# One fused graph network and mixture-of-experts kernel: per-graph experts on column halves, and another cut of the tokens into chunks

## The chip, the cores and the metric

The kernel runs on one core of one Trainium2 chip. Its engines are TensorE (PE in the profile), VectorE (DVE), ScalarE (ACT), GpSimd (POOL) and SyncE (SP), which here only issues DMAs. The metric is the device time of one execution in microseconds. The kernel before took 1437.38 us (median of 3 runs, 1434.12 to 1442.22).

## The reference

Input are 128 graphs of 64 nodes with 256 features, so 8192 tokens, and a 64x64 adjacency matrix for each graph. Four steps follow, each added to its input:

```python
x = x + _L0_gnn_ref(_layernorm(x, axis=-1), adj, nodemask, L0_gnn_Wqk, L0_gnn_Wv)
x = x + _L0_ffn_ref(_layernorm(x, axis=-1), L0_ffn_wg, L0_ffn_bg, L0_ffn_w1, L0_ffn_w3, L0_ffn_w2)
x = x + _L1_gnn_ref(_layernorm(x, axis=-1), adj, L1_gnn_W1, L1_gnn_b1, L1_gnn_W2, L1_gnn_b2, L1_gnn_W3, L1_gnn_b3)
x = x + _L1_ffn_ref(_layernorm(x, axis=-1), L1_ffn_Wg, L1_ffn_bg, L1_ffn_We, L1_ffn_be)
```

The first is an attention-like graph layer: `w = q . (adj @ k)`, a softmax over the nodes of the graph, and that weight times `v`. The second is a mixture of 8 experts with two experts for each token:

```python
for e in range(E):
    h = jax.nn.gelu(xt @ w1[e], approximate=False) * (xt @ w3[e])
    out = out + comb[:, e:e + 1] * (h @ w2[e])
```

The third is three graph convolutions, `adj @ (x @ W) + b`, with relu after the first two. The fourth picks one of 16 experts for a whole graph, from the mean over its nodes:

```python
scores = jax.nn.softmax(jnp.mean(x, axis=1) @ Wg + bg, axis=-1)
idx = jnp.argmax(scores, axis=-1)
gate = jnp.take_along_axis(scores, idx[:, None], axis=-1)
W_sel = We[idx]
b_sel = be[idx]
y = jnp.einsum('bsd,bdo->bso', x, W_sel) + b_sel[:, None, :]
return gate[:, :, None] * y
```

## The kernel before

128 tokens make a tile (two graphs), four tiles a group; there are 64 tiles and 16 groups. The order on each engine is written out by hand, engine by engine, and semaphores join the engines. Each engine works strictly in the order of its own program. There are three phases.

Phase A (to about 242 us) runs over the 16 groups: the first graph layer, and the routing of the tokens. Routing is done in four chunks of `CHUNK_G = (3, 4, 5, 4)` groups. When a chunk is routed, GpSimd copies each token's normalized row to two places in `xs_dram`, sorted by expert, with indirect DMAs (`scatter`, L608, two for each tile; `UNITS` says how many tiles in which step, `TILES_BEFORE_LOAD` how many before the load of each expert's weights).

Phase F (about 242 to 962 us) runs over 135 items, each 128 sorted rows of one expert. It walks the experts twice. The first run takes the `FI` = 49 full tiles that the first two chunks (`FIRST = 2`, `FG` = 7 groups) are sure to hold; it waits for `all_scattered(FG)` and for the first tables (`tabled`). The second run takes the other 86 items and waits for all scatters. DVE computes the tables of the second run (`items(1)`) and the places of the results (`y_slots`) between its items. GpSimd loads each expert's weights (`prepare`) when the expert two before it is done.

Phase C (about 962 us to the end) runs over the groups again. `stage_c` of group g holds, on TensorE: adjacency product (L1171) and weight product (L1185) of layer 0, transposes of the normalized x3 of group g-1 (L1195), the same two products of layer 1, the logits of the gate (L1202), adjacency product of layer 2, the first half of its weight product, the gate spread over the rows (L1209), the second half, and the expert products of group g-1 (L1223). DVE adds the bias (`add_bias`, L1729), gathers x2 from two expert results and the residual (`add_x2`, L1628), takes statistics (L1267, L1273), sums the nodes (L1749), computes the gate (L1763 to L1775), takes it from PSUM (`take_gate`, L1783 and L1784), adds x3 (`add_x3`, L1736), and ends the group (`finish`, L1791 and L1797). ScalarE copies from PSUM (L917, L931), applies relu (L922) and normalizes (L897). GpSimd gathers the expert results (`gather_y`, L720, 8 for each group), gathers the rows of `be` (`gather_be`, L729, 4), and computes the reciprocal root of the variance for x2 (`norm2`) and for x3 (`rsqrt`), L579 to L585.

In the expert products the two graphs of a tile share one matmul output of 128 rows: `n3z` holds x3 transposed, with zeros in the columns of the other graph, and all 16 experts lie in SBUF as `we_sb`, loaded once during phase F. TensorE reads the expert's number into a register ahead of each graph.

Of the kernel before, what the change touches and what calls it, by code (L numbers as in the profile page):

```python
# [30 lines left out]
P = 128  # L31
# [3 lines left out]
GT = 4  # L35
# [7 lines left out]
CHUNK_G = (3, 4, 5, 4)  # L43
# [61 lines left out]
def program(nc, x, adjT, maskT, wqkT, wv, wvT, wg0, bg0, w1, w3, w2, gw, gb, wg1, bg1, we, be, const, out):  # L105
    ctx = ExitStack()
    with ctx:
# [73 lines left out]
        n3z = c(GT * KD * 2 * P, "p (j k g n) -> p j k g n", j=GT, k=KD, g=2)  # L181
        we_at = c.at
        we_sb = c(E1 * KD * D)
# [62 lines left out]
        hrelu, n3 = xg[:, 0], xg[:, 1]  # L246
        slot_now = sb("slot_now", [P, 2, GT * 2], I32)
# [99 lines left out]
        we_in = sem("we_in")  # L347
        n3z_zeroed = sem("n3z_zeroed")
        x2_in = [sem(f"x2_in{s}") for s in range(2)]
# [23 lines left out]
        n3z_ready = sem("n3z_ready")  # L373
# [18 lines left out]
        UNITS = (3, 3, 3, 3, 4, 4, 4, 4, 0)  # L392
        TILES_BEFORE_LOAD = (8, 4, 4, 4, 0, 0)
        ROUTE_AT = (4, 8, 13)
# [9 lines left out]
        def _(sp):  # L404
# [116 lines left out]
            for g in range(GROUPS - XS, GROUPS):  # L521
                sp.wait_ge(x1_n1_out[g % XS], 32 * (g // XS + 1))
            for par in range(2):
                load_c(At(0, par))
                load_adj_c(At(0, par))

            def load_we(h, par):

                e = 2 * h + par - (FI + 5)
                sp.dma_start(we_sb[:, ds(e * (KD * D), KD * D)].rearrange("p (k n) -> p k n", k=KD),  # L530
                             we[ds(e, 1), :, :].rearrange("e (k p) n -> p (e k) n", p=P)).then_inc(we_in, 16)

            def stage_f_we(h, par):
                stage_f(h, par)
                load_we(h, par)

            looped(sp, FI + 5, FI + 5 + E1, stage_f_we)
            looped(sp, FI + 5 + E1, ITEMS - 1, stage_f)
# [9 lines left out]
            def stage_c(nxt2, nxt, prev):  # L548
                def body(h, par):
# [4 lines left out]
                    if prev:  # L554
                        store_out(At(h, par, -1))
                return body

            straight(0, 1, stage_c(True, False, False))
            straight(1, 4, stage_c(True, True, True))
            looped(sp, 4, GROUPS - 2, stage_c(True, True, True))  # L560
            straight(GROUPS - 2, GROUPS - 1, stage_c(False, True, True))
            straight(GROUPS - 1, GROUPS + 1, stage_c(False, False, True))
# [6 lines left out]
        def _(pool):  # L569
# [89 lines left out]
            for g in range(GROUPS):  # L659
# [12 lines left out]
                for u in range(now):  # L672
                    if unit == 0:
                        rsqrt_x(g + 2)
                        pool.wait_ge(routed, 1)
                    elif unit == CHUNK_T0[1]:
                        rsqrt_x(g + 2)
                        pool.wait_ge(routed, 2)
                    elif u == 2 and unit > CHUNK_T0[1] + 2 and g + 2 < GROUPS:
                        rsqrt_x(g + 2)  # L680
                    elif u == 2 and 2 < unit < CHUNK_T0[1]:
                        rsqrt_x(g + 2)
                    scatter(unit // GT, unit % GT)
                    unit += 1
                if not now and g + 2 < GROUPS:
                    rsqrt_x(g + 2)
# [67 lines left out]
            pool.memset(n3z.rearrange("p j k g n -> p (j k g n)"), 0.0).then_inc(n3z_zeroed, 1)  # L754
# [1156 lines left out]
```

## Time and profile before

| | before |
|---|---|
| runs | 1437.38, 1434.12, 1442.22 us |
| profiled execution | 1435.88 us |
| its span | 1434.2 us |
| TensorE busy | 1314.6 us (92%) |
| DVE, ACT, POOL busy | 794.6 (55%), 526.2 (37%), 634.1 us (44%) |
| mean granted TensorE clock | 0.969 |
| moved by DMA | 192.79 MB, 134 GB/s over the span |

The time of the profiled execution is 1.7 us above the span, which runs from the first to the last instruction. The busy share of TensorE is near its full value in phases F and C and lower in phase A. The granted clock is a share of full speed: 1.00 is 2.4 GHz, 0.50 is 1.2 GHz.

### The profile page before, as it was taken

The numbers are of one execution on the slowest core, as the hardware profiler recorded it, in microseconds if no ns is written. First come the engines' busy times: TensorE is split into PE (matmuls) and PEld (weight loads), VectorE is DVE, ScalarE is ACT, GpSimd is POOL, SyncE is SP. The second block draws the span as 40 slices with busy tenths as digits, with TensorE's granted clock in tenths as the row PEclk, the third lists the DMA queues.
The fourth block names the chain that finished last, engine by engine and source line by source line (L and its number), as shares of the span: only waits on it lengthen the run. The fifth ranks groups of instructions, "written<-read, shape, count | busy, mean of one in ns | idle before, by whom it ended". The sixth has DMA issues, their size and how long they took to land.

```text
span 1434.2 us, 28149 instructions
## 1 busy us (share of the span) xinstructions
PE 1314.6 (92%) x7190; PEld 1065.7 (74%) x7191; DVE 794.6 (55%) x2202; ACT 526.2 (37%) x1116; POOL 634.1 (44%) x777
## 2 busy tenths in 40 slices
PE   7989986997899939999999999976999999999996
PEld 4555544886788838889888888865777877777774
DVE  2688877567444414444444444443666666666664
ACT  4656544531232312332333323323433433443441
POOL 3645685455443773302320330034646646555522
PEclk9999998999999969999999999998999999999998
DMA  9657564455554648544432431122334433333312
GB/s 291 188 175 223 174 220 161 155 181 168 168 173 143 213 153 248 150 137 138 143 99 95 143 99 53 55 72 70 103 83 106 116 86 106 106 95 87 111 33 59
DMA packets 151089, 192.79 MB, mean 134 GB/s; under 512 B 31360, under 2 KB 124288, under 8 KB 151040
## 3 DMA queue, kind: packets, MB, share of 16 engines
q0 software_dynamic: 41728, 100.69, 24.5%
q1 hardware_dynamic: 109312, 91.53, 20.7%
q8 instruction: 21, 0.34, 0.1%
q14 instruction: 28, 0.23, 0.1%
HBM read 129.64 MB, written 62.52 MB: 134 GB/s over the span
## 4 chain that ended last, share of the span: by engine, by line
PE 52%; POOL 4%; issue 3%; DVE 2%; ACT 2%; DMA 1%; DVEq 0%; ACTq 0%; POOLq 0%; SPq 0%
PE bank L1095 25%; PE bank L1185 11%; PE bank L1223 6%; PE bank L1171 5%; PE bank L1119 3%; POOL work L729 2%; PE bank L1087 1%; POOL work L720 1%; ACT work L897 1%; PE bank L1195 1%; ACT xg L922 1%; DVE work L1729 1%; POOL rstd L581 1%; DMA work<-xs_dram 0%; PE bank L1209 0%
## 5 line engine op out<-in xcount | busy, mean ns | idle before, releaser
L861 ACT ACTIVATE hsT_hi<-bank 128x512 fp32r<-128x512 f32 x135 | 80.7, 598 | 375.6 <-PE bank L1119 375.6
L1653 DVE TENSOR_TENSOR work<-bank,work 128x512 f32<-128x512 f32 x135 | 93.3, 691 | 179.7 <-PE bank L1095 89.8
L1095 PE MATMUL bank<-w_hi,xsT_hi 128*128 x540 | 182.9, 420 | 0.0
L1185 PE MATMUL bank<-gw_sb,work 128*128 128x256 f32 x768 | 180.7, 386 | 0.9 <-ACT work L917 0.9
L1095 PE MATMUL bank<-w_lo,xsT_hi 128*128 x540 | 171.5, 400 | 0.0
L1095 PE MATMUL bank<-w_hi,xsT_lo 128*128 x540 | 169.0, 394 | 0.0
L632 POOL DMA_DIRECT2D w_hi<-in_w x48 | 35.6, 756 | 295.9 <-PE bank L1095 293.9
L1185 PEld LDWEIGHTS bank<-gw_sb,work 128*128 128x128 f32 x768 | 141.5, 191 | 18.9 <-ACT work L917 1.1
L720 POOL DMA_INDIRECT work<-ys_dram,slot_now x128 | 125.1, 977 | 47.8 <-issue 34.1
L608 POOL DMA_INDIRECT xs_dram<-xg,slot_now x128 | 126.2, 986 | 39.0 <-issue 33.1
L1223 PE MATMUL bank<-work 128*128 x512 | 137.4, 402 | 4.1 <-issue 2.7
L729 POOL DMA_INDIRECT work<-in_be,expert x64 | 68.4, 1069 | 153.3 <-DVE expert L1784 138.7
L1646 DVE TENSOR_TENSOR hsT_lo<-bank,hsT_hi 128x512 fp32r<-128x512 f32 x135 | 93.4, 692 | 76.5 <-ACT hsT_hi L861 75.6
L639 POOL TENSOR_TENSOR w_lo<-work,w_hi 128x1024 fp32r<-128x1024 f32 x48 | 113.6, 2385 | 36.3 <-issue 35.2
L1005 PE MATMUL bank<-work 128*128 128x512 f32 x256 | 126.5, 618 | 0.4 <-issue 0.4
L1223 PEld LDWEIGHTS bank<-work 128*128 128x128 f32 x512 | 89.4, 192 | 49.4 <-issue 40.8
L1095 PEld LDWEIGHTS bank<-w_hi,xsT_lo 128*128 128x128 f32 x540 | 103.0, 191 | 24.4
L1729 DVE TENSOR_TENSOR work<-bank,gb_sb 128x512 f32<-128x512 f32 x96 | 66.3, 690 | 98.9 <-PE bank L1185 98.9
L1095 PEld LDWEIGHTS bank<-w_lo,xsT_hi 128*128 128x128 f32 x540 | 103.2, 191 | 23.7
L856 ACT ACTIVATE work<-bank 128x512 f32<-128x512 f32 x135 | 80.7, 598 | 95.7 <-PE bank L1095 95.7
L1659 DVE COPY work<-bank 128x256 f32<-128x256 f32 x135 | 57.3, 425 | 97.2 <-PE bank L1095 97.2
L1095 PEld LDWEIGHTS bank<-w_hi,hsT_hi 128*128 128x128 f32 x540 | 83.2, 191 | 26.4 <-issue 16.2
(186 smaller groups left out, 2336.1 us busy)
## 6 DMA issues: line engine op xcount, KB each, us to landing
work<-in_w POOLq DMA_DIRECT2D x48, 512.0 KB, 4.9
w_hi<-in_w POOLq DMA_DIRECT2D x48, 512.0 KB, 5.7
work<-xs_dram SPq DMA_DIRECT2D x135, 128.0 KB, 2.1
ys_dram<-work SPq DMA_DIRECT2D x135, 128.0 KB, 1.7
work<-in_x SPq DMA_DIRECT2D x16, 512.0 KB, 5.2
x_dram<-work SPq DMA_DIRECT2D x16, 512.0 KB, 3.0
n_dram<-work SPq DMA_DIRECT2D x16, 512.0 KB, 3.7
xg<-n_dram POOLq DMA_DIRECT2D x16, 512.0 KB, 4.7
```

What stands on the lines that cost most here:

```text
L608: pool.indirect_dma_start(xs_dram, IndirectOffsetOnAxis(ap=at, axis=0), xg[:, q % 2, j], None).then_inc(scattered[q % 2], 16)
L639: pool.tensor_tensor(in_ring(w_lo, w, slot), w_raw[w], in_ring(w_hi, w, slot).bitcast(F32), ALU.subtract).then_inc(lo_done, 1)
L720: pool.indirect_dma_start(yg[:, g.slot, j, c], None, ys_dram, IndirectOffsetOnAxis(ap=at, axis=0)).then_inc(yg_in[g.slot], 16)
L729: pool.indirect_dma_start(beg[:, j], None, be, IndirectOffsetOnAxis(ap=expert[:, g.slot, j:j + 1].bitcast(U32), axis=0)).then_inc(beg_in[g ...
L856: act.activation(g_sb[:, i.slot], bank[2 + i.slot][:, :], ACT.Gelu).then_inc(gelu_done, 1)
L861: act.activation(hsT_hi[:, i.slot], bank[0][:, :], ACT.Copy).then_inc(hsT_hi_ready, 1)
L1005: mm = pe.matmul(bank[2 + t % 3][:, :], xnT[:, t % GT, k], zvw[:, k, 0:2 * D], start=(k == 0), stop=(k == KD - 1))
L1095: mm = pe.matmul(to, a[:, k * P:(k + 1) * P], w[:, ds(w_columns + k * n, n)], start=(a is hi and w is w_hi and k == 0), stop=(a is lo and ...
L1185: mm = pe.matmul(bank[2 + pair][:, j * D:(j + 1) * D], hT[:, 2 * pair + j, k], gw_sb[:, layer, k], start=(k == 0), stop=(k == KD - 1))
L1223: mm = pe.matmul(bank[6 + pair][:, j * D:(j + 1) * D], n3z[:, 2 * pair + j, k, b], we_sb[:, ds(e * (KD * D) + k * D, D)], start=(b == 0 an ...
L1646: dve.tensor_tensor(hsT_lo[:, i.slot], bank[0][:, :], hsT_hi[:, i.slot].bitcast(F32), ALU.subtract).then_inc(hsT_ready, 1)
L1653: dve.tensor_tensor(h_sb[:, i.slot], bank[4 + i.slot][:, :], g_sb[:, i.slot], ALU.mult).then_inc(h_done, 1)
```

## The change

Phase C. An expert product is now computed for each graph alone: 64 stationary columns of `n3T` (no zeros), and output rows 0 to 63 or 64 to 127 of the bank, which are the two column halves of TensorE's array. The experts are no longer all in SBUF; SyncE reads the eight numbers of a group and loads the eight matrices (256 KB each) into one of two slots of `we_sb`, after `take_gate`. The expert products and `finish` move one stage later: in stage g they belong to group g-2, and an 18th stage follows where there were 17. On TensorE they stand after the logits and after the spread of the gate. The residual x1 is loaded into a buffer of its own, `x1_sb`, as soon as that is free, not into x2. On DVE `add_x2` and its statistics come earlier, and `finish` stands ahead of `add_x3`. On GpSimd `norm2` comes ahead of `gather_be`.

Phases A and F. The chunks are 3, 5, 4, 4 groups, so that the first run of phase F has 57 items and waits for 8 groups; the tables of the second run are computed in two pieces, and the tables after them come an item later.

```diff
-CHUNK_G = (3, 4, 5, 4)
+CHUNK_G = (3, 5, 4, 4)
...
-        UNITS = (3, 3, 3, 3, 4, 4, 4, 4, 0)
-        TILES_BEFORE_LOAD = (8, 4, 4, 4, 0, 0)
-        ROUTE_AT = (4, 8, 13)
+        UNITS = (3, 3, 2, 2, 2, 5, 5, 5, 5)
+        TILES_BEFORE_LOAD = (8, 4, 2, 2, 0, 0)
+        ROUTE_AT = (4, 9, 13)
...
             def load_c(g):
-                wait(sp, x3_done, g.n - 1)
-                sp.dma_start(x2[:, g.slot], tokens4(x1_dram, g.n)).then_inc(x2_in[g.slot], 16)
+                wait(sp, half_sum, g.n)
+                sp.dma_start(x1_sb[:, :, :], tokens4(x1_dram, g.n)).then_inc(x1_in, 16)
...
+            def load_we(g):
+                sp.wait_ge(expert_ready, g.n + 1)
+                sp.sem_inc(sp_held, 1)
+                wait(sp, out_mm, 2 * (g.n - 1))
+                sp.sem_inc(sp_held, 1)
+                for j in range(GT):
+                    for b in range(2):
+                        e = sp.value_load(expert[b * NODES:b * NODES + 1, g.slot, j:j + 1], min_val=0, max_val=E1 - 1)
+                        sp.dma_start(we_sb[:, g.slot, j, b], we[ds(e, 1), :, :].rearrange("e (k p) n -> p (e k) n", p=P)
+                                     ).then_inc(we_in[g.slot], 16)
...
                     if nxt2:
                         gather_y(At(h, par, 2))
+                    if nxt:
+                        norm2(At(h, par, 1))
                     if prev:
                         gather_be(At(h, par, -1))
-                    if nxt:
-                        norm2(At(h, par, 1))
...
             def graph_expert(g, pair):
 
-                pe.wait_ge(expert_ready, g.n + 1)
+                pe.wait_ge(we_in[g.slot], 16 * 2 * GT * (g.used + 1))
+                pe.wait_ge(n3T_ready, 2 * g.n + pair + 1)
                 wait(pe, ysum_done, 2 * (g.n - 1) + pair + 1)
-                pe.sem_inc(pe_held, 1)
                 for j in range(2):
-                    for b in range(2):
-                        e = pe.value_load(expert[b * NODES:b * NODES + 1, g.slot, 2 * pair + j:2 * pair + j + 1],
-                                          min_val=0, max_val=E1 - 1)
-                        for k in range(KD):
-                            mm = pe.matmul(bank[6 + pair][:, j * D:(j + 1) * D], n3z[:, 2 * pair + j, k, b],
-                                           we_sb[:, ds(e * (KD * D) + k * D, D)],
-                                           start=(b == 0 and k == 0), stop=(b == 1 and k == KD - 1))
+                    for k in range(KD):
+                        for b in range(2):
+                            rows = slice(b * NODES, (b + 1) * NODES)
+                            mm = pe.matmul(bank[6 + pair][rows, j * D:(j + 1) * D],
+                                           n3T[:, g.slot, 2 * pair + j, k, rows], we_sb[:, g.slot, 2 * pair + j, b, k],
+                                           start=(k == 0), stop=(k == KD - 1))
                 mm.then_inc(out_mm, 1)
...
-            items(1)
+            items_load(1)
             straight(15, 16, stage_f(True, True, True))
+            items_row(1)
+            straight(16, 17, stage_f(True, True, True))
             y_offsets()
```

TensorE in phase C, one stage of the loop before, from the transposes on (in the names, `work` is the large SBUF area that holds most tiles, `xg` the buffer of relu's result and of the normalized x3):

```order
L1195 MATMUL bank<-cst,xg 128x128 x8
L1171 MATMUL bank<-work,xg 128x128 x8
L1185 MATMUL bank<-gw_sb,work 128x256 x8
L1202 MATMUL bank<-wg_sb,m_T 8x16 x2
L1171 MATMUL bank<-work,xg 128x128 x8
L1185 MATMUL bank<-gw_sb,work 128x256 x4
L1209 MATMUL bank<-spread,cst 128x8
L1185 MATMUL bank<-gw_sb,work 128x256 x4
L1220 TENSOR_LOAD expert
L1220 ISA x2
L1223 ISA
L1223 MATMUL bank<-work 128x256
```

The same stage of TensorE now:

```order
L1191 MATMUL bank<-cst,xg 128x128 x8
L1167 MATMUL bank<-work,xg 128x128 x8
L1181 MATMUL bank<-gw_sb,work 128x256 x8
L1198 MATMUL bank<-wg_sb,m_T 8x16 x2
L1218 MATMUL bank<-work 64x256 x8
L1167 MATMUL bank<-work,xg 128x128 x8
L1181 MATMUL bank<-gw_sb,work 128x256 x4
L1205 MATMUL bank<-spread,cst 128x8
L1218 MATMUL bank<-work 64x256 x8
L1181 MATMUL bank<-gw_sb,work 128x256 x4
```

The expert matmuls (L1223, now L1218) have moved from the end of the stage to two places inside it, and the register loads ahead of them are gone; the stage now ends with the weight product.

DVE before, from `take_gate` to the end of a stage:

```order
L1783 COPY gate<-bank 128x4
L1784 CAST expert<-bank 128x4
L1729 TENSOR_TENSOR work<-bank,gb_sb 128x512 x2
L1267 BN_STATS st<-work 128x6 x4
L1273 BN_AGGR mv<-st 128x2 x4
L1736 TENSOR_TENSOR work<-work 128x1024
L1267 BN_STATS st<-work 128x6 x4
L1273 BN_AGGR mv<-st 128x2 x4
L1791 TENSOR_TENSOR work<-bank,work 128x512 x2
L1797 SCALAR_TENSOR_TENSOR work<-work,gate 128x256 x4
```

DVE now, from the last bias addition to the end of a stage:

```order
L1735 TENSOR_TENSOR work<-bank,gb_sb 128x512 x2
L1787 COPY gate<-bank 128x4
L1788 CAST expert<-bank 128x4
L1795 TENSOR_TENSOR work<-bank,work 128x512 x2
L1801 SCALAR_TENSOR_TENSOR work<-work,gate 128x256 x4
L1742 TENSOR_TENSOR work<-work 128x1024
L1264 BN_STATS st<-work 128x6 x4
L1270 BN_AGGR mv<-st 128x2 x4
```

`take_gate` now stands behind the last bias addition, the statistics of x2 have left this place, and `finish` (L1791 and L1797, now L1795 and L1801) stands ahead of `add_x3` (L1742).

GpSimd before, one stage from the gathers of the expert results on:

```order
L720 DMA work<-ys_dram,slot_now 128x256 x8
L729 DMA work<-in_be,expert 128x256 x4
L579 TENSOR_TENSOR ve<-mv,cst 128x4
L580 REGISTER_ALU
L581 TENSOR_TENSOR rstd<-ve,cst 128x4
L583 TENSOR_TENSOR shift<-mv,rstd 128x4
```

GpSimd now:

```order
L721 DMA work<-ys_dram,slot_now 128x256 x8
L585 TENSOR_TENSOR ve<-mv,cst 128x4
L586 REGISTER_ALU
L587 TENSOR_TENSOR rstd<-ve,cst 128x4
L589 TENSOR_TENSOR shift<-mv,rstd 128x4
L590 REGISTER_ALU
L591 TENSOR_TENSOR shift<-shift,cst 128x4
L730 DMA work<-in_be,expert 128x256 x4
```

The gathers of `be` (L729, now L730) have moved behind the root for x2; the root for x3 follows them in both.

## Rows read from the trace of the kernel before

**Rows 1.** By stretch: busy us (count) of PE, PEld, DVE, ACT, POOL; then PEclk, DMA

```profile
240.00:250.00 10.00, 2.96 (x10) 2.28 (x11) 7.56 (x30) 2.60 (x6) 3.54 (x9) 0.50 0.48 157
...
1200.00:1300.00 100.00, 98.07 (x515) 77.26 (x514) 66.87 (x194) 37.84 (x83) 55.58 (x75) 1.00 0.38 95
```

**Rows 2.** the chain of waits in phase C: start us, us, what

```profile
977.84 3.78 PE bank L1171 x16
...
1220.40 1.87 PE bank L1171 x16
...
1384.29 2.05 PE bank L1171 x16
```

**Rows 3.** The timeline of one period in phase C: start us, us, engine, line

```profile
1209.61 1.99 PE L1185 MATMUL bank<-gw_sb,work 128*128 128x256 f32 x8
...
1209.98 0.15 DVE L1784 CAST expert<-bank 128x4 int32<-128x4 f32 x1
...
1211.04 0.94 POOL L729 DMA_INDIRECT work<-in_be,expert  x1 [7.34 <-DVE expert L1784]
...
1211.64 0.69 DVE L1729 TENSOR_TENSOR work<-bank,gb_sb 128x512 f32<-128x512 f32 x1 [0.90 <-PE bank L1185]
...
1214.13 1.19 DVE L1736 TENSOR_TENSOR work<-work 128x1024 f32<-128x1024 f32 x1
...
1214.79 1.35 POOL L729 DMA_INDIRECT work<-in_be,expert  x1 [0.30 <-issue]
1215.35 1.40 DVE L1267 BATCH_NORM_STATS2 st<-work 128x6 f32<-128x256 f32 x4
...
1216.94 0.38 DVE L1273 BATCH_NORM_AGGREGATE mv<-st 128x2 f32<-128x6 f32 x4 [0.19 <-DVE st L1267]
...
1218.01 0.20 POOL L579 TENSOR_TENSOR ve<-mv,cst 128x4 f32<-128x4 f32 x1
...
1219.64 0.20 POOL L585 TENSOR_TENSOR shift<-shift,cst 128x4 f32<-128x4 f32 x1
...
1219.93 1.29 DVE L1791 TENSOR_TENSOR work<-bank,work 128x512 f32<-128x512 f32 x2 [2.61 <-DMA work<-in_be,expert]
...
1220.24 2.03 PE L1171 MATMUL bank<-work 128*128 128x128 f32 x16
...
1221.25 1.67 DVE L1797 SCALAR_TENSOR_TENSOR work<-work,gate 128x256 f32<-128x256 f32 x4
...
1222.11 3.68 PE L1185 MATMUL bank<-gw_sb,work 128*128 128x256 f32 x16
...
1222.80 2.06 ACT L897 ACTIVATE xg<-work,shift,rstd 128x256 f32<-128x256 f32 x4
...
1225.62 1.04 PE L1195 MATMUL bank<-cst,xg 128*128 128x128 f32 x8
...
1236.82 2.00 PE L1185 MATMUL bank<-gw_sb,work 128*128 128x256 f32 x8
```

**Rows 4.** instructions by line in phase C: xcount | busy us, mean ns

```profile
L1223 PEld LDWEIGHTS bank<-work 128*128 128x128 f32 x512 | 89.4, 192 | 49.4 <-issue 40.8
...
L1202 PEld LDWEIGHTS bank<-wg_sb,m_T 128*8 128x8 f32 x64 | 2.4, 87 | 8.0 <-issue 5.0 <-DVE m_T L1749 3.0
```

**Rows 5.** the timeline at the first transposes of phase C

```profile
1005.70 1.09 PE L1195 MATMUL bank<-cst,xg 128*128 128x128 f32 x8
```

**Rows 6.** timeline of GpSimd and TensorE, scatters and first sorted rows

```profile
177.86 0.18 POOL L601 COPY slot_now<-slot_i 128x8 int32<-128x8 int32 x1
...
232.98 0.96 POOL L608 DMA_INDIRECT xs_dram<-xg,slot_now  x1 [0.30 <-issue]
...
242.54 0.69 PE L1087 MATMUL bank<-cst,work 128*128 128x128 f32 x2
...
466.61 2.19 POOL L632 DMA_DIRECT2D w_hi<-in_w  x3 [14.25 <-PE bank L1095]
...
533.03 0.69 PE L1087 MATMUL bank<-cst,work 128*128 128x128 f32 x2 [22.89 <-DMA work<-xs_dram]
```

More of the change, by code:

```diff
@@ L345, in program @@
         ys_out = [sem(f"ys_out{s}") for s in range(2)]
-        we_in = sem("we_in")
-        n3z_zeroed = sem("n3z_zeroed")
-        x2_in = [sem(f"x2_in{s}") for s in range(2)]
+        we_in = [sem(f"we_in{s}") for s in range(2)]
+        x1_in = sem("x1_in")
         adjc_in = [sem(f"adjc_in{s}") for s in range(2)]
@@ L671, in _ @@
                 now = UNITS[g - SCATTER_FROM] if g >= SCATTER_FROM else 0
-                for u in range(now):
-                    if unit == 0:
+                first = unit
+                for unit in range(first, first + now):
+                    if unit == first + (0 if first in CHUNK_T0 else 2) and g + 2 < GROUPS:
                         rsqrt_x(g + 2)
[L675 to L682, printed above, removed]
+                    if unit in CHUNK_T0:
+                        pool.wait_ge(routed, CHUNK_T0.index(unit) + 1)
                     scatter(unit // GT, unit % GT)
-                    unit += 1
-                if not now and g + 2 < GROUPS:
+                unit = first + now
+                if g + 2 < GROUPS and now <= (0 if first in CHUNK_T0 else 2):
                     rsqrt_x(g + 2)
@@ L1191, in n3_transposes @@
                     pe.wait_ge(n3_done, g.n + 1)
-                    wait(pe, n3z_ready, 2 * g.n - 2 + pair + 1)
+                    wait(pe, n3T_ready, 2 * g.n - 2 + pair + 1)
                     for j in range(2):
@@ L1534, in y_slots, with items_load @@
                     dve.tensor_copy(y_slot.rearrange("p t c -> p (t c)"), y_at[:, 0]).then_inc(y_placed, 1)
-            def items(part):
+            def items_load(part):
                 n, at = PART_ITEMS[part], part * FI
@@ L1545, in items, with items_row @@
                                        ALU.min, ALU.add))
+                step(dve.tensor_scalar(n_used[:, :], n_end[0:1, :], float(at + 1), None, ALU.add))
+                step(dve.tensor_tensor(n_used[:, :], n_used[:, :], const_of(f"last{part}", 1), ALU.max))
+                step(dve.tensor_scalar(used_at[:, part * E0:(part + 1) * E0], n_used[:, :],
+                                       float(1 + at + PART_ITEMS[part]), None, ALU.min))
+            def items_row(part):
+                n, at = PART_ITEMS[part], part * FI
+                past = tile_e[:, 0:n, :]
+                count = tile_f[:, 0:n]
                 step(dve.tensor_tensor(past, past, jump[0:1, :].unsqueeze(1).to_broadcast([1, n, E0]), ALU.mult))
@@ L1550, in items @@
                     step(dve.tensor_scalar(count, count, taken[0:1, 0:1], None, ALU.add))
-                step(dve.tensor_scalar(row_of[:, at:at + n], count, float(P), None, ALU.mult))
-                step(dve.tensor_scalar(n_used[:, :], n_end[0:1, :], float(at + 1), None, ALU.add))
-                step(dve.tensor_tensor(n_used[:, :], n_used[:, :], const_of(f"last{part}", 1), ALU.max))
-                dve.tensor_scalar(used_at[:, part * E0:(part + 1) * E0], n_used[:, :], float(1 + at + PART_ITEMS[part]),
-                                  None, ALU.min).then_inc(tabled, 1)
+                dve.tensor_scalar(row_of[:, at:at + n], count, float(P), None, ALU.mult).then_inc(tabled, 1)
             route = [Route(part) for part in range(CHUNKS)]
@@ L1592, in _ @@
                 if g == ROUTE_AT[1] + 4:
-                    items(0)
+                    items_load(0)
+                    items_row(0)
                 dot_w(GT * g)
```

130 lines of the change are left out of this document (62 added, 68 removed).

## The prediction, made before the run

> **What bounds the kernel now.** I read the busy share by stretch first, then the chain of waits, then one group of the last phase row by row. The reader is to see in [rows 1] that TensorE is busy 98 of 100 us in the last phase (C), and in [rows 2] that the chain there runs over TensorE and comes back to the adjacency product of the next group every (1384.29 - 1220.40) / 6 = 27.32 us. In [rows 3], one period, TensorE goes from the end of the third layer (1209.61 + 1.99 = 1211.60, called E) through the expert products to the next adjacency product at 1220.24 (the chain of [rows 2] counts it from 1220.40, where the records before it end): 8.6 us for 32 records. Then come adjacency and weight product, 5.4 us, up to the transposes of the previous group at 1225.62, and 13.2 us from there to the next E (1236.82 + 2.00 = 1238.82). 8.6 + 5.4 + 13.2 = 27.2. TensorE is the bound, but only just: the transposes need the normalized x3 of the group before, and ScalarE hands that over at 1222.80 + 2.06 = 1224.86, only 0.8 us ahead. This chain (add x3, statistics, GpSimd's reciprocal root, ScalarE's normalization) is hidden by the expert products. [Rows 6] show the other hole: 22.89 us of TensorE waiting for sorted rows in phase F.
>
> **Part 1, experts on column halves.** Taken away: half of the output columns of each expert matmul, the zero padding, and TensorE's eight register loads a group. The count of matmuls stays 16 (32 records). At the old spacing of 3.68 us for 16 records [rows 3] they would cost 7.4 us where the old 8.6 include the register loads; 7.0 to 8.6 is the upper bound. If the two halves run side by side, the streams cost half, 3.5. Between them the weight loads set the pace: 87 ns for a load of 8 columns, 192 ns for 128 [rows 4], so by straight line about 136 ns for 64; 32 x 136 = 4.35, and I take 4.5 us.
> The Trainium skill bears on this. Its page "TensorE: Matmul & The Clock Gate", Part 3, gives 2.38x for three column tiles side by side; by it the 32 records cost about 3.5 us and the total would be some 14 us lower than mine. Its page "TensorEngine Tiling (Array Packing)", Key Properties, says against it that changing the tiling mode drains TensorE; this happens four times a group here, and no row of mine prices it.
>
> **What the move does to x3.** The expert products of group g-2 now stand inside the stage, so between E and the transposes only 5.4 us of TensorE work are left. At the same time the chain from E to the transposes grows. From [rows 3]: bias add of the last pair 0.73 (to 1212.33); the two small gate copies 0.2; then finish, which has moved ahead of add x3: 1219.93 to 1221.25 + 1.67 = 2.99. GpSimd's gather of be now waits for that finish (beg has one buffer, and finish of g-2 now runs after E); from release to first gather 0.91 (1210.13 to 1211.04); four gathers 5.10 (to 1214.79 + 1.35). x3 and its statistics take 1.2 + 2.0 (1214.13 to 1217.32) and lie beside the gathers; the reciprocal root stands behind them on GpSimd, 1.83 (1218.01 to 1219.84). ScalarE 2.06, hand-over to TensorE 0.2. Sum 0.73 + 0.2 + 2.99 + 0.91 + 5.10 + 1.83 + 2.06 + 0.2 = 14.0 us. Minus 5.4 of cover, TensorE sits idle 8.6 us in each period.
> Two smaller terms. The granted clock: [rows 1] show 0.50 in 240 to 250 us, where TensorE worked 2.96 of 10 us, and the first 16 adjacency records after the long wait at 977.84 took 3.78 us against 2.03 [rows 2, 3]. With 8.6 us idle each time I charge 2.0 us (transposes and first adjacency product at half clock); bounds 0 and 3.2. And exp of the gate now waits behind the statistics of x2 on DVE, which holds ScalarE's copy: 0.3.
> New period: 14.0 + 13.2 + 4.5 + 2.0 + 0.3 = 34.0 us against 27.3.
> What is late behind the waits: ScalarE is in order, so relu and copies stand behind the normalization, and DVE's bias add finds DVE free by E + 7.2; neither ends after the transposes. The gather of y for the next group starts after the reciprocal root and has a whole period. SyncE's eight weight loads (2 MB a group) start at E + 1 and are needed at about E + 21; I price them at nothing, but if they landed 3 us late, they would cost 3 us a group. The early residual load removes a wait that hides today: x2 is ready in time.
>
> **Sum of phase C.** Transposes of group 0 stand at 1005.70 [rows 5] in both kernels, since the chain of group 0 is the same. E1 = 1005.70 + 13.2 = 1018.9. There is no finish yet, so the chain is 14.0 - 3.0 = 11.0: transposes at 1029.9, E2 = 1029.9 + 13.2 + 4.5 + 2.0 = 1049.6. Thirteen periods on: E15 = 1049.6 + 442 = 1491.6. Before: 1384.29 - 0.2 + 18.6 = 1402.7 (the span from 1220.24 to 1238.82 added). Difference +88.9. Tail: 31.5 us after E15 before (to the span's end). Now the transposes come at 14.0 instead of about 8.5 (+5.5), the last gather of be waits for a finish that itself waits for expert products and for the gate (+6), and the last group's experts wait for their loads (+3): +14.5, bounds 5 and 25.
>
> **Part 2, chunks.** The run of full tiles (49 items before, 57 now) may start when 8 groups are scattered instead of 7. The second chunk is routed one group later. GpSimd took 56.1 us for 16 tiles (177.86 to 232.98 + 0.96, [rows 6]); five root calculations of some 2.05 in it leave 11.4 for four tiles. Now 20 tiles and four roots: 57 + 8 = 65 us from about 190.7 on (12.8 later, nearly one group of this phase; 242.54 / 16 = 15.2 is the mean), so to 256; with landing and load, TensorE's first rows come near 263 instead of 242.54. About 5 of these 21 us were idle before too ([rows 1], 240 to 250). Start +16 (10 to 20).
> The hole: before, 466.61 (expert 5 done) to 533.03 is 66.4 us of loads, 16 tiles of scatter and the first row load; TensorE had 43.5 us of items in it, 9 of 4.84. The same chain now has more cover: by the reference's own routing, experts 6 and 7 have 13 full tiles left in the first run instead of 11, so 11 x 4.84 = 53.2 and a hole of 13.2: -9.7. Tables in two pieces: -1.6, an estimate (half of a stall of 3.2; 0 to -3.2). Sum +4.7.
>
> **Total.** 1434.2 + 4.7 + 88.9 + 14.5 = 1542.3 span; outside the span 1.7 (1435.88 - 1434.2), so 1544. The profiled run stands 1.5 below the median 1437.38, less than the runs differ.
>
> **Rivals.**
> A: the column halves do not overlap, or the loads of experts arrive late: experts 7.0 instead of 4.5, 14 x 2.5 = +35: 1579. For it: fp32 records and a weight load ahead of each. Against: the two halves alternate by address.
> B: the clock stays up: 14 x 2.0 less, 1516. For it: each idle stretch is only 8.6 us; against it, [rows 1] at 240.
> C, the other side: the chain over x3 is not exposed, because GpSimd or DVE take it up earlier than I read. Then TensorE is the bound at 13.2 + 5.4 + 4.5 = 23.1 us: 13 x -4.2 = -55, about -4 before that, tail +10, chunks +5: 1391. It decides once the chain from E is under 5.4 + 4.2 = 9.6 us; I find 14.0 by the program's order, so little speaks for it.
> D: the chunks do the opposite of what I sum (start +4, hole gone): -22: 1520 with the rest as forecast.
> E: the x3 chain is exposed by 4 us only (gathers overlap) and the clock holds: period 27.4 + small, about 1460.
>
> **How the numbers follow.** Forecast 45%, A 22%, B 15%, D 5%, C 7%, E 6%. Predicted 1544. The range 1492 to 1588 holds forecast, A, B and D. Its ends: experts 3.5 and no clock loss against 7.0 and full loss. A difference of 0.5% (7 us) is what a measurement of this kernel can tell from none. Faster 0.07 (C), within 0.02, slower 0.91.
>
> **What would show it.** In the new profile: TensorE idle about 8 us in each period just ahead of the transposes, released by ScalarE's normalization; period 34; granted clock under 1 in phase C; GpSimd's be gathers starting right after finish's last instruction; expert records spaced 0.14 us. For part 2: first sorted rows on TensorE near 263 us, the hole 13 us. Wrong if TensorE is over 95% busy in phase C, if the wait ahead of the transposes is under 3 us, or if the weights' loads release the expert products.

## The result, and the profile after

The changed kernel takes 1532.12 us (median of 4 runs, 1530.18 to 1532.95) against 1435.75 us; ratio 1.065, 95% interval 1.063 to 1.068. It is slower, by 96 us. The prediction said 1544, range 1492 to 1588.

From the page of the changed kernel, its span, busy time by engine and the rows by slice:

```profile
span 1529.7 us, 28220 instructions
...
PE 1269.9 (83%) x7190; PEld 1038.4 (68%) x7191; DVE 792.9 (52%) x2186; ACT 526.9 (34%) x1084; POOL 635.9 (42%) x776
...
PE   7989984898899978999999999586777766777743
...
PEclk9999996999999998999999999798888988889876
```

The last third of the span is phase C. TensorE is busy six to seven tenths of it where [rows 1] have 98 of 100 us, and the granted clock is no longer full. The waits of TensorE from 900 us to the end (us in total, times, longest) name who it waits for:

```profile
PE bank L1191 <- ACT xg L897: 135.9, 16, 13.8
PE bank L1167 <- ACT work L897: 17.0, 1, 17.0
PE bank L1218 <- DMA work<-in_we: 15.0, 1, 15.0
```

The first row is new: 16 waits of the transposes (L1191) for ScalarE's normalization of x3 (L897), 8.5 us each. The second, the entry into phase C, stands in the kernel before too (16.7 us). The third is the tail. One period of the timeline shows what the transposes wait for; it answers to [rows 3]:

```profile
1217.50 1.99 PE L1181 MATMUL bank<-gw_sb,work 128*128 128x256 f32 x8
1219.33 1.95 PE L1167 MATMUL bank<-work 128*128 128x128 f32 x16
1219.53 0.69 DVE L1735 TENSOR_TENSOR work<-bank,gb_sb 128x512 f32<-128x512 f32 x1 [3.42 <-PE bank L1181]
...
1220.20 0.15 DVE L1788 CAST expert<-bank 128x4 int32<-128x4 f32 x1
...
1221.11 3.68 PE L1181 MATMUL bank<-gw_sb,work 128*128 128x256 f32 x16
...
1221.58 1.67 DVE L1801 SCALAR_TENSOR_TENSOR work<-work,gate 128x256 f32<-128x256 f32 x4
...
1223.36 1.22 DVE L1742 TENSOR_TENSOR work<-work 128x1024 f32<-128x1024 f32 x1
1224.07 1.42 POOL L730 DMA_INDIRECT work<-in_be,expert  x1 [10.09 <-DVE work L1801]
...
1228.29 1.09 POOL L730 DMA_INDIRECT work<-in_be,expert  x1 [0.30 <-issue]
...
1229.41 0.40 POOL L585 TENSOR_TENSOR ve<-mv,cst 128x4 f32<-128x4 f32 x1
...
1231.60 2.07 ACT L897 ACTIVATE xg<-work,shift,rstd 128x256 f32<-128x256 f32 x4 [9.69 <-POOL shift L591]
...
1233.80 1.96 PE L1191 MATMUL bank<-cst,xg 128*128 128x128 f32 x8 [9.01 <-ACT xg L897]
...
1235.56 3.57 PE L1167 MATMUL bank<-work,xg 128*128 128x128 f32 x16
```

Read it downwards. The third layer ends at 1217.50 + 1.99 = 1219.49 (E). VectorE adds the bias, copies the gate, and does finish of the group before the last until 1223.25. That releases GpSimd's gathers of be (10.09 us of idle time end there), which end at 1229.38. Only then comes the root of x3, then ScalarE, and the transposes at 1233.80, 14.3 us after E. TensorE had 5.4 us of work in that time. Its next records (a record is one matmul as the profile lists it; a float32 product makes two) run slow: 1.96 us for the transposes and 3.57 us for the adjacency product, 1.04 and 2.15 us in the kernel before at the same count.

Below, "E to T" is from the end of the third layer to the next transposes, and "T to E" the rest of the period, both means over groups 3 to 13 read from the timelines. Before, they are 14.1 and 13.3 us (period 27.4); after, 14.2 and 18.4 (period 32.6). So E to T did not get shorter, although 8.6 us of products left it: a wait took their place. The products came on top in T to E.

### The profile page after: what moved, and what is told of

It reads as the page before. It is cut to its first block, busy times and chain, and to the rows that moved or that the text cites. A ratio compares the mean times of both kernels' runs of the same rounds, so it can differ in the third digit from the quotient of the medians.

```text
span 1529.7 us, 28220 instructions
## 1 busy us (share of the span) xinstructions
PE 1269.9 (83%) x7190; PEld 1038.4 (68%) x7191; DVE 792.9 (52%) x2186; ACT 526.9 (34%) x1084; POOL 635.9 (42%) x776
## 4 chain that ended last, share of the span: by engine, by line
PE 44%; POOL 7%; DVE 4%; issue 4%; ACT 2%; DMA 1%; SPq 1%; DVEq 0%; POOLq 0%; ACTq 0%
PE bank L1091 21%; PE bank L1181 8%; PE bank L1167 5%; POOL work L730 4%; PE bank L1218 4%; PE bank L1115 2%; PE bank L1191 2%; ACT xg L897 2%; DVE work L1801 2%; POOL rstd L587 1%; DVE work L1795 1%; PE bank L1083 1%; POOL work L721 1%; DMA work<-in_we 0%; DMA work<-xs_dram 0%
## 5 line engine op out<-in xcount | busy, mean ns | idle before, releaser
L730 POOL DMA_INDIRECT work<-in_be,expert x64 | 69.0, 1078 | 192.1 <-DVE work L1801 161.8
L1191 PE MATMUL bank<-cst,xg 128*128 128x128 f32 x128 | 30.6, 417 | 135.9 <-ACT xg L897 135.9
L1191 PEld LDWEIGHTS bank<-cst,xg 128*128 128x128 f32 x128 | 24.4, 218 | 142.3 <-issue 110.8
L1091 PEld LDWEIGHTS bank<-w_hi,xsT_hi 128*128 128x128 f32 x540 | 92.7, 192 | 11.4
```

Source lines behind the costliest of these rows:

```text
L730: pool.indirect_dma_start(beg[:, j], None, be, IndirectOffsetOnAxis(ap=expert[:, g.slot, j:j + 1].bitcast(U32), axis=0)).then_inc(beg_in[g ...
L1091: mm = pe.matmul(to, a[:, k * P:(k + 1) * P], w[:, ds(w_columns + k * n, n)], start=(a is hi and w is w_hi and k == 0), stop=(a is lo and ...
L1191: mm = pe.transpose(bank[4 + pair][:, (j * KD + k) * P:(j * KD + k + 1) * P], n3[:, 2 * pair + j, k * P:(k + 1) * P], ident)
```

## Experiments

**The two parts apart.** The first kernel is the one before with the chunk part alone, the second the changed one with it taken back:

```diff
-CHUNK_G = (3, 4, 5, 4)
+CHUNK_G = (3, 5, 4, 4)
...
-        UNITS = (3, 3, 3, 3, 4, 4, 4, 4, 0)
-        TILES_BEFORE_LOAD = (8, 4, 4, 4, 0, 0)
-        ROUTE_AT = (4, 8, 13)
+        UNITS = (3, 3, 2, 2, 2, 5, 5, 5, 5)
+        TILES_BEFORE_LOAD = (8, 4, 2, 2, 0, 0)
+        ROUTE_AT = (4, 9, 13)
```

Expected of the chunk part alone:

> The kernel before with the chunk part alone (chunks of 3, 5, 4, 4 groups, tables in two pieces, scatter order, item counts); the last phase is that of before. Theory: the later start of the full tiles (+16 us) and the shorter hole (-9.7 us) and the tables (-1.6 us) nearly cancel: +4.7 us by the prediction, +6.5 us if the first adjacency product moves as it did in the changed kernel (984.35 against 977.84): 1440 to 1444 us, ratio 1.003 to 1.005. Rival: the start costs little and the hole alone counts: -5 to -10 us, ratio 0.993 to 0.996.

Measured: 1443.36 us against 1437.3, ratio 1.0036 (1.0018 to 1.0054), which is +5.2 us. Expected of the expert part alone:

> The changed kernel with the chunk part taken back, so the expert part and the early residual load alone. Theory: the two parts add up, and nearly all of the loss is here: 69.8 us up to the end of the last group's third layer and 19.2 us of tail, +89 us: 1525 us, ratio 1.062. Rival: the chunk part changes what the last phase finds, and the parts don't add up: then this is off 1525 by more than 3 us.

Measured: 1525.83 us, ratio 1.061 (1.058 to 1.064), which is +87 us by the ratio. The parts add up: 5 + 87 = 92 of the 94 to 96 us. Nearly all of the loss is the expert part.

**Take the gathers off the chain.** GpSimd does the root of x3 first:

```diff
-                    if prev:
-                        gather_be(At(h, par, -1))
                     if cur:
                         rsqrt(At(h, par).n, 0, mv2, mv4_done, ve2, ve4_done, rstd2, pow4_done, shift2, rstd4_done)
+                    if prev:
+                        gather_be(At(h, par, -1))
```

> The changed kernel with GpSimd's four gathers of the expert biases behind the reciprocal root of the group instead of ahead of it. Theory (the gathers are on the chain from the third layer to the transposes): finish ends 1223.25, root begins 1229.41, 6.2 us; without the gathers only x3 and its statistics lie between, some 3.3 us, so -2.9 us a group, period 29.5 instead of 32.4, 14 groups, -40 us: 1492 us. Rival (TensorE's wait comes from elsewhere, as a transfer or DVE's queue): no change within 3 us. Second rival: the gathers are only pushed onto the gather of y and the time comes back there: -10 to -20 us.

Measured: 1501.42 us, -31 us. E to T fell from 14.2 to 11.4, close to the 2.9 us a group expected. But T to E rose from 18.4 to 19.25. One period of its timeline on TensorE:

```profile
1190.11 1.97 PE L1191 MATMUL bank<-cst,xg 128*128 128x128 f32 x8 [6.07 <-ACT xg L897]
...
1191.87 3.62 PE L1167 MATMUL bank<-work,xg 128*128 128x128 f32 x16
```

The wait is shorter (6.07 us), yet the adjacency product is slow in every period (3.62 us), while in the changed kernel it was 3.4 to 3.6 us in about every second one and 2.4 to 2.7 in the others. Another 5 us went once, in the period after group 1 (33.7 instead of 28.6 us). There the experts of group 0 wait for their weights:

```profile
1045.01 3.68 PE L1218 MATMUL bank<-work 128*64 128x256 f32 x16 [5.54 <-DMA work<-in_we]
```

So the theory holds for the chain, but it expected 9 us more of gain than there was.

**Fill the wait.** 16 products whose results nobody reads, ahead of the transposes:

```diff
+                    if prev and cur:
...
+                        for i in range(16):
+                            pe.matmul(bank[5][:, 0:D], hT[:, i % 2, i // 2 % 2], gw_sb[:, 0, 0], start=True, stop=True)
                     if prev:
                         n3_transposes(gp)
```

> The changed kernel with 16 idle products (32 records of 256 columns, some 7.4 us) on TensorE in the 9 us wait ahead of the transposes, results unused. Theory (slow records behind the wait are the granted clock falling in the wait): transposes back at 1.04 us instead of 1.96 and the adjacency product at 2.15 us instead of up to 3.57, -1.5 us a group, -20 us: 1512 us. Rival (records behind the wait are slow for another reason): unchanged within 3 us, or slower where the filler runs past the hand-over.

Measured: 1516.26 us, -16 us (runs from 1508.69 to 1516.39). The same place in its timeline on TensorE:

```profile
1214.55 7.07 PE L1232 MATMUL bank<-gw_sb,work 128*128 128x256 f32 x32
1223.73 1.09 PE L1191 MATMUL bank<-cst,xg 128*128 128x128 f32 x8 [2.11 <-ACT xg L897]
1224.66 2.26 PE L1167 MATMUL bank<-work,xg 128*128 128x128 f32 x16
```

The stretch from 1200 to 1300 us (columns as in [rows 1]), first of the changed kernel, then of this one:

```profile
1200.00:1300.00 100.00, 71.86 (x432) 59.98 (x433) 53.37 (x150) 35.47 (x70) 48.97 (x65) 0.86 0.53 150
```

```profile
1200.00:1300.00 100.00, 93.85 (x576) 77.16 (x574) 57.26 (x170) 37.35 (x75) 50.01 (x69) 1.00 0.51 148
```

The granted clock is 1.00 instead of 0.86. E to T stays 14.2, T to E falls from 18.4 to 16.9 us. More work on TensorE made the kernel faster. The clock's share of the loss is 1.5 us a group. (The profile, and with it these means, is of the run at 1508.69 us, the shortest of the five.)

**Take finish off the chain too.** On top of the late gathers, all expert products stand ahead of the third adjacency product, and finish ahead of the third bias. Of the edit, the part on VectorE:

```diff
...
+                    if prev2:
+                        finish(gpp)
                     if cur:
                         add_bias(g, 2)
                     if prev:
                         take_gate(gp)
-                    if prev2:
-                        finish(gpp)
```

> As gather_late, and moreover both halves of the expert products ahead of the third adjacency product and finish ahead of the third bias addition, so that finish too is off the chain. Theory: 2.99 us less from the third layer to the transposes, 11.4 to 8.4 us. Of that 5.4 us are covered by TensorE's own work, so it idles only 3 us; the clock then holds as it does ahead of the first group's transposes (1.09 us after 8.05 us from E), and transposes to the next third layer go from 19.2 back to about 17: period 25.4 against 30.7, 14 x -5.2 = -73 us: 1428 us, about the kernel before. Rival (what finish takes is given back as a wait of the third layer for DVE): period 28 or more, 1465 us or more.

Measured: 1487.89 us. E to T is 8.2 us, as expected (8.4), and the transposes take 1.09 us. But T to E is 20.4 us on average instead of 17, so the theory missed. The period, 28.6 us, lies where the rival had put it, but its reason does not show: TensorE has no wait for VectorE in the third layer. TensorE's waits from 1100 to 1350 us:

```profile
PE bank L1191 <- ACT xg L897: 21.1, 8, 2.9
PE bank L1218 <- DMA work<-in_we: 17.4, 8, 4.0
```

The second row was absent inside the loop of the changed kernel. In one period (E at 1203.22 us):

```profile
1205.26 9.83 SPq L545 DMA_DIRECT2D work<-in_we  x8
...
1220.53 5.36 PE L1218 MATMUL bank<-work 128*64 128x256 f32 x32 [2.15 <-DMA work<-in_we]
```

The expert weights are eight loads that SyncE issues 1.23 us apart from E + 2. TensorE is at the experts 15.2 us after E and waits until 17.3. Once the x3 chain was shorter, the weight loads became a second wait, 2.0 us a period on average, beside the 2.4 us (21.1 us in all) that the x3 chain still costs. The rest of the 3.4 us by which T to E missed is slower records: these 32 took 5.36 us where 3.67 is the time at full clock, and the granted clock was 0.93 from 1200 to 1300 us.

**Are the column halves side by side?**

```diff
-                    for k in range(KD):
-                        for b in range(2):
+                    for b in range(2):
+                        for k in range(KD):
                             rows = slice(b * NODES, (b + 1) * NODES)
```

> The changed kernel with the expert products of one column half behind those of the other (inner loop over the two parts of the contraction) instead of alternating. Theory (the 117 ns a record come from the two halves running side by side, which wants neighbours on different halves): three of four neighbours... of eight records of a tile six have a neighbour on their own half, and the 3.76 us a group rise towards the 7.4 us of full-width records, +1.5 to +3.5 us a group, 1555 to 1580 us. Rival (117 ns is set by the smaller weight load, with no overlap): 3.76 us as before, 1532 us within 3.

Measured: 1531.96 us, no change. 16 records take 2.00 us, 1.95 in the changed kernel. So the low price doesn't need halves that alternate from product to product. A record with 64 columns of weights costs about half of one with 128 (117 against 230 ns, both with 256 columns moving), in either order. Whether the two halves run at the same time stays open: also "in turn" the half changes every four records, and no run used one half alone.

**Cheaper products at the old place.** The kernel before with column halves and fixed experts. The register loads stay, both of a tile ahead of its products:

```diff
+                    es = [pe.value_load(expert[b * NODES:b * NODES + 1, g.slot, 2 * pair + j:2 * pair + j + 1],
+                                        min_val=0, max_val=E1 - 1) for b in range(2)]
...
-                            mm = pe.matmul(bank[6 + pair][:, j * D:(j + 1) * D], n3z[:, 2 * pair + j, k, b],
-                                           we_sb[:, ds(e * (KD * D) + k * D, D)],
-                                           start=(b == 0 and k == 0), stop=(b == 1 and k == KD - 1))
+                            mm = pe.matmul(bank[6 + pair][rows, j * D:(j + 1) * D], n3z[:, 2 * pair + j, k, b, rows],
+                                           we_sb[:, (2 * j + b) * (KD * D) + k * D:(2 * j + b) * (KD * D) + (k + 1) * D],
+                                           start=(k == 0), stop=(k == KD - 1))
```

> The kernel before, with only the expert products turned into column halves at their old place at the end of the stage; it takes the weights of fixed experts, not of the chosen ones (the register loads stay), so its output isn't the reference's. Theory (x3's chain is hidden by only 0.8 us in the kernel before): E to transposes cannot fall under 13.3 us, so -0.7 us a period however cheap the products are: 15 x -0.7 = -10 us, 1427 us, with TensorE waiting 3 us ahead of the transposes. Rival (TensorE bounds the phase): products 8.6 to about 5 us, -3.6 us a period, 1383 us.

Measured: 1445.58 us, ratio 1.0059 (1.0039 to 1.0080), slower. Neither theory gave that. Its waits on TensorE from 1100 to 1350 us:

```profile
PE bank L1224 <- issue: 20.6, 36, 0.8
PE bank L1171 <- ACT work L897: 18.6, 9, 2.4
```

Two rows of its timeline, where TensorE runs slower:

```profile
1259.15 2.45 PE L1171 MATMUL bank<-work 128*128 128x128 f32 x16 [2.41 <-ACT work L897]
1261.39 4.93 PE L1185 MATMUL bank<-gw_sb,work 128*128 128x256 f32 x16
```

Two more things were under the 8.6 us of products: the register loads (L1224, 0.6 us for each 8 records), and the chain of x2 through GpSimd and ScalarE, for which the next adjacency product waits 2.1 us. The second is what holds the time. In the period from E at 1223.14 us, the products end 6.8 us after E, but the adjacency product begins at 8.6, as in the kernel before. There ScalarE hands over x2 with almost nothing to spare, at 1218.09 + 2.07 = 1220.16 for a product at 1220.24:

```profile
1218.09 2.07 ACT L897 ACTIVATE work<-work,shift,rstd 128x256 f32<-128x256 f32 x4 [9.82 <-POOL shift L585]
```

The chain of x3, which the theory took for the limit, never comes last here: no wait stands ahead of the transposes in these 250 us. E to T stays at 14.0 us or more. And with TensorE idle in small pieces, the granted clock is 0.97 from 1200 to 1300 us: the weight product takes 4.93 us instead of 3.68 where it is slow, and in about every second period E to T is 15.4 to 15.8 us. The mean period is 28.0 us instead of 27.4, which over 13 periods is the 8 us lost. The profiled E of its first group also came 5.6 us later, which belongs to the spread told of below.

**Late residual load.** The load of x1 as in the kernel before:

```diff
-                wait(sp, half_sum, g.n)
-                sp.dma_start(x1_sb[:, :, :], tokens4(x1_dram, g.n)).then_inc(x1_in, 16)
+                wait(sp, x3_done, g.n - 1)
+                sp.dma_start(x2[:, g.slot], tokens4(x1_dram, g.n)).then_inc(x2_in[g.slot], 16)
```

> The changed kernel with the residual x1 loaded as in the kernel before (straight into x2, once x3 of two groups earlier is done). Theory: the early load removes a wait that is hidden anyway, 0 within 3 us: 1532 us. Rival: SyncE waits for x3 ahead of the expert weights' loads, which then start 4.5 us later and release the expert products: up to +4 us a group, 1545 to 1590 us.

Measured: 1534.48 us (1530.05 to 1536.53) against 1532.12. The early load is worth nothing that can be measured.

**Cover the chain again.** Here x3 gets four buffers and be two, so that the expert products can cover the chain and finish can come a group later:

```diff
-        x3 = c(2 * GT * D, "p (s j n) -> p s j n", s=2, j=GT)
+        x3 = w_lo[:, 0:4 * GT * D].bitcast(F32).rearrange("p (s j n) -> p s j n", s=4, j=GT)
...
                     if cur:
                         times_w(g, 2, (1,))
+                    if prev2:
+                        graph_expert(gpp, 0)
+                        graph_expert(gpp, 1)
...
+                    if prev3:
+                        finish(gp3)
                     if cur:
                         add_bias(g, 2)
```

> The changed kernel with the chain over x3 shortened and covered again: expert products of group g-2 stand at the end of the stage, ahead of the next adjacency product (9.2 us of cover instead of 5.4); finish is one group later and ahead of the third bias addition (x3 in four buffers, be in two, in the memory of the weights that phase F no longer needs); the gathers of be run one stage later. Theory: the chain is 8.2 us as measured in finish_early, under the 9.2 us of cover, so TensorE never waits, its clock holds, and the weights, needed at E + 22 us, are there (they arrived at E + 16 to 17 in finish_early). Period 13.2 + 5.4 + 3.8 = 22.4 us against 32.4; E15 at 1027.4 + 14 x 22.5 = 1342, tail about 45: 1389 us. Rival: GpSimd, with 8 gathers of y, 4 of be and two roots, some 22.6 us a group, becomes the bound: period 24 to 25, 1410 to 1425 us.

Measured: 1407.23 us, ratio to the kernel before 0.980 (0.975 to 0.984): faster than both. The period is 8.94 + 14.73 = 23.7 us, 3.7 less than before, with the clock at 1.00. It was forecast at 22.4, and the whole at 1389 us, so this was 18 us too low: 12.5 us up to E15 and 6 us of tail (51.2 instead of 45). GpSimd, the rival's bound, releases no wait of TensorE. The difference in the period is one wait of TensorE, from 1100 to 1350 us:

```profile
PE bank L1183 <- ACT work L919: 14.0, 10, 1.6
```

The weight product of the third layer waits for ScalarE's copy (L919), which stands in order behind the exponential of the gate, and that behind VectorE's statistics of x2. The prediction had priced this wait at 0.3 us, and inside the changed kernel the expert products hide it. With four buffers the loops of ScalarE and VectorE are also written out; what that does by itself wasn't tried.

**The tail, and the chunks once more.**

> As covered, and the last group's eight weight loads are issued by SyncE and ScalarE, four each. Theory (the 15 us that the last experts wait are mostly the issuing of eight loads, 1.23 us each, one behind the other): 4.9 us less than covered. Rival (the transfers of 2 MB themselves take the time): 0 to -1 us.

Measured: 1406.76 us, no change that can be told. The test did not reach its question. Two waits of finish in the tail of that kernel, and the last of TensorE:

```profile
1372.60 1.29 DVE L1804 TENSOR_TENSOR work<-bank,w_hi 128x512 f32<-128x512 f32 x2 [5.29 <-DMA out<-work]
...
1390.25 1.29 DVE L1804 TENSOR_TENSOR work<-bank,w_hi 128x512 f32<-128x512 f32 x2 [14.51 <-DMA out<-work]
...
1391.09 6.40 PE L1228 MATMUL bank<-work 128*64 128x256 f32 x32 [12.65 <-DVE work L1804]
```

The four loads on each queue were issued in 4.3 to 4.4 us instead of 9.7 for eight, but the gate stands behind a finish that waits for the store of an earlier group, and the last products wait for the finish ahead of them. What eight loads in a row cost the tail stays open.

> As covered_tail, with the chunks of the kernel before (3, 4, 5, 4, tables in one piece). Theory (the chunk part alone costs 5.2 us, whatever the last phase): -5 us against covered_tail. Rival: 0 within 2 us.

Measured: 1408.26 us (1406.75 to 1412.32) against 1406.76. The -5 us did not come, and the rival (0 within 2 us) fits. The profiled E of the first group shows how little one profile can say here: it was 997.6, 1003.2, 1003.2 and 1005.8 us in the four kernels with the old chunks, and 998.7 to 1006.0 us in the nine with the new ones up to this point. That spread is wider than the effect. On the kernel before, with 12 and 17 runs, the +5.2 us is clear of noise (2.6 to 7.8). On the changed kernel the part costs 6 us (1532.1 against 1525.8), and here none, with four runs each. Why it differs stays open.

**One step too far.** Four waits of covered_tail taken away at once; the edit shows the two on VectorE:

```diff
+                    if prev3:
+                        finish(gp3)
                     if cur:
                         add_bias(g, 0)
...
-                    if nxt:
-                        stats_x2(g1)
                     if prev:
                         graph_gate(gp)
-                    if prev3:
-                        finish(gp3)
+                    if nxt:
+                        stats_x2(g1)
```

> As covered_tail, with four waits taken away that its trace shows: (1) the gate's steps stand ahead of the statistics of x2 on VectorE, so that the exponential no longer holds ScalarE's copies of the third adjacency product (1.4 us a group: transposes to the next third layer 14.7 us where the kernel before has 13.2); (2) finish stands first in the stage, behind the expert products, where VectorE is idle; (3) the output has two buffers, since in the tail finish waited for the store of the group before, which stood behind the weight loads on SyncE, and the last expert products waited for that finish (12.7 us); (4) in the tail the store is issued ahead of the weight loads. Theory: period 22.3 us instead of 23.64, 13 x -1.3 = -17 us; tail -5 us for the gate that no longer waits for a store and -3 us for the last expert products: 1382 us. Rival: GpSimd, with some 22.6 us of gathers and roots a group, becomes the bound: period 23.0 or more, 1392 us or more.

Measured: 1498.12 us, 91 us more than covered. The theory said 1382, the rival 1392 or more because GpSimd becomes the bound; neither named what happened. VectorE's longest waits from 1100 to 1350 us:

```profile
DVE work L1806 <- DMA w_hi<-in_be,expert: 68.7, 8, 10.3
```

The place in the timeline:

```profile
1210.07 0.95 POOL L734 DMA_INDIRECT w_hi<-in_be,expert  x1 [0.30 <-issue]
...
1215.17 1.09 PE L1203 MATMUL bank<-cst,xg 128*128 128x128 f32 x8 [1.70 <-ACT xg L901]
1216.43 1.29 DVE L1806 TENSOR_TENSOR work<-bank,w_hi 128x512 f32<-128x512 f32 x2 [8.06 <-DMA w_hi<-in_be,expert]
...
1220.77 3.78 PE L1179 MATMUL bank<-work,xg 128*128 128x128 f32 x16 [4.51 <-ACT xg L926]
```

I had counted when GpSimd issues the gathers of be, not when they land. The last one is issued by 1211.02, and finish starts at 1216.43, 5.4 us later. Since finish now stands first, the bias of the first layer, relu and the second adjacency product stand behind it: TensorE waits 4.5 us and its clock falls again (3.78 us for the adjacency product). The first edit, the gate ahead of the statistics, does work where no finish stands in the stage yet: T to E of group 1 is 13.1 us, and 14.8 in covered. What the edits are worth in the whole wasn't tried one by one, so it stays open.

## Why the prediction was right

- *The products.* Forecast 4.5 us a group, bounds 3.5 and 7.0; measured 3.76. The estimate by straight line from weight loads (136 ns) was too high: 16 weight loads of 64 columns (half a group) took 1.49 us, 93 ns each. The estimate of 3.5 us that the prediction put beside the page "TensorE: Matmul & The Clock Gate" of the Trainium skill, Part 3, was nearer. But it is 7.0 halved, and does not follow from the page's 2.38x for three tiles: 2.38 / 3 for each tile makes 1.59x for two, an estimate of 7.0 / 1.59 = 4.4 us. Whether tiles ran side by side no run here shows. The drain at a change of tiling mode (the Trainium skill, "TensorEngine Tiling (Array Packing)", Key Properties) cost too little to matter: 2 x 16 records with four changes take 2 x 1.87 = 3.74 us to the next record, and 32 in one block with two changes (finish_early, at 1248.14 us) take 3.60.
- *The chain over x3.* Forecast 14.0 us, measured 14.0 to 14.3, nearly step by step: bias to 1220.22, finish to 1223.25, gathers 1224.07 to 1229.38, root to 1231.48, ScalarE 2.07. That finish and the gathers are on it was shown by taking them off: -2.7 and then -3.2 us from E to T.
- *The clock.* Forecast 2.0, measured 1.5 us a group by filling the wait.
- *The exponential.* Forecast 0.3. In the changed kernel it costs nothing; the expert products hide it. Uncovered (in covered) it is 1.4 us.
- *The period and its sum.* Forecast 34.0, measured 32.5 over the thirteen periods. That is about 19 us less, and they began 1.7 us later than forecast (E2 at 1056.0 instead of 1049.6 + 4.7 = 1054.3): E15 came at 1478.96, where 1491.6 + 4.7 = 1496.3 was expected.
- *The tail.* Forecast +14.5, measured 50.7 - 31.5 = +19.2. The first term, later transposes (+5.5), came true (13.8 us after E15). The other two, +6 for the last gather of be and +3 for "the last group's experts wait for their loads", made 9 where 13.8 was measured, and only the loads are on the path: the gathers are issued by 1511.35 us, and the experts still wait until 1518.34. The loads are issued one behind the other, and with no other group to fill the time TensorE waits 15 us:

```profile
1502.44 9.71 SPq L545 DMA_DIRECT2D work<-in_we  x8
...
1518.34 5.58 PE L1218 MATMUL bank<-work 128*64 128x256 f32 x32 [15.02 <-DMA work<-in_we]
```

- *The chunks.* Forecast +4.7, measured +5.2 on the kernel before. In the profile the first sorted rows reach TensorE at 264.75 us and the hole is 13.8, where 263 and 13.2 were forecast ([rows 6] for before):

```profile
264.75 0.66 PE L1083 MATMUL bank<-cst,work 128*128 128x128 f32 x2 [15.04 <-DMA work<-xs_dram]
...
578.22 0.68 PE L1083 MATMUL bank<-cst,work 128*128 128x128 f32 x2 [13.77 <-DMA work<-xs_dram]
```

  But 5 us is no larger than what the start of phase C differs from profile to profile, and the part cost nothing on the covered kernel, so this agreement is weak.
- *Errors that cancelled.* The phase was 17.3 us too high and the tail 4.7 too low; the span came out 12.6 under the forecast. That they cancelled in part is luck.
- *Slips in the working.* The upper end of the range does not follow from its terms: experts at 7.0 and full clock loss give 1544 + 35 + 17 = 1596, not 1588, and 3.5 without clock loss gives 1502; 1492 needs the tail at its lower bound too. D's own terms (4 - 22.9 - 1.6) give -20.5 instead of -22, so 1519. The result lies inside either way.
- *The rivals.* A fell with the 3.76 us: the products cost no 7.0, and inside the loop they never waited for the loads. (In the tail they did, which the prediction had named as a sign of being wrong; it had priced it there at 3 us.) B fell with the clock of 0.86. C needed a chain under 9.6 us; the run covered is that case made on purpose, with 8.2 us, and it is faster than before. E fell with the chain. D fell with the chunk part alone.
- *What the prediction did not see.* It called the x3 chain hidden "by only 0.8 us" in the kernel before. The x2 chain stood under the same products with about 0.1 us to spare, and it was not named; the register loads it counted only as a part of the 8.6 us. In the changed kernel this did no harm to the forecast, since no wait for x2 shows in its loop.

## What to carry to other kernels

When an operation on the busy engine is made cheaper and moved, ask first what waits were hidden under its old place. Here 8.6 us of products covered the chain of x3, the chain of x2 and the register loads, and taking them away gave nothing back: E to T stayed at 14 us with them moved (the change) or made cheaper (halves_in_place). List for each chain the time from its start to its use, beside the cover that is left, and count a gather until its data lands, not until it is issued. A stretch of 6 to 9 us in which TensorE is idle costs twice here, in the wait and in slower records behind it.

## What the runs showed of the hardware

- Useless products in a wait made the kernel 16 us faster: the records behind the wait ran at the full granted clock (adjacency 2.26 us instead of up to 3.62).
- Behind waits of 5 to 9 us the transposes took 1.96 to 1.97 us, behind waits of 2 to 3 us 1.09 us. The shorter of the long waits was not kinder: behind waits of about 6.1 us (gather_late) the next product was slow in every period (3.62 us), behind 8.7 to 9.0 us in about every second one.
- A float32 product with 64 columns of weights and 256 moving took 117 ns a record, one with 128 columns 230 ns, whether the two halves alternated product by product (1.95 us for 16 records) or in pairs (2.00 us).
- GpSimd's indirect gathers of be are issued 1.25 us apart, and the data of the last one was there 5.4 us after its issue ended (run best).
